# A two-layer adaLN block: ScalarE instead of VectorE scales the rows of layer 1's attention norm

### What is the reference?

```python
x = L0_attn_x                                   # (32, 256, 128)
...                                             # layer 0: attention, then fp4 feed-forward
h = _layernorm(x, axis=-1) * (1 + ca) + sa      # layer 1: the norm that the change touches
x = x + ga * _L1_attn_ref(h, ...)               # RWKV-like: two more norms, k/v/r, wkv scan, channel mix
h = _layernorm(x, axis=-1) * (1 + cb) + sb
x = x + gb * _L1_ffn_ref(h, ...)

def _layernorm(x, axis=-1, eps=1e-05):
    m = jnp.mean(x, axis=axis, keepdims=True)
    v = jnp.var(x, axis=axis, keepdims=True)
    return (x - m) / jnp.sqrt(v + eps)
```

### What was edited?

`c1n` leaves VectorE's list and enters ScalarE's, in the same four sequences. It becomes one ScalarE operation per tile of 128 rows (two per sequence), with the tile's column of factors as the scale. All other entries keep their order.

```diff
@@ ScalarE @@
+            def c1n(u):
+                scale_rows("a1", u, "x2_rows", norm[1][:, tiles(u), :])
...
             b1v(0, 3)
             weights_out(1, 0)
+            c1n(0)
             c1(0)
             b1(0, 2)
...
             c1v(1)
             b4(0, 2)
             c5s(0)
+            c1n(1)
             c1(1)
...
             c1v(2)
             c5s(1)
             b5(0, 3)
+            c1n(2)
             b1v(1, 0)
             c5m(1)
             c1(2)
...
             c1v(3)
             b1(1, 0)
             c2n(2)
+            c1n(3)
             c6(1, 0)
             c6(1, 1)
             c2(2)
@@ VectorE @@
-            def c1n(u):
-                dve.wait_ge(s_rstd["a1"], u + 1)
-                v.tensor_tensor(norm[1][:, tiles(u), :], centered_rows("x2_rows", u),
-                                rstd["a1"][:, tiles(u)].unsqueeze(2).to_broadcast([P, UT, H]), ALU.mult).then_inc(s_norm["a1"], UT)
...
             b1m(0, 2, 1)
-            c1n(0)
             b1m(0, 2, 2)
...
             b4(0, 2, 2)
-            c1n(1)
             b4q(0, 2, 0)
...
             c9(0)
-            c1n(2)
             b1n(1, 0)
...
             c6s(1, 1)
-            c1n(3)
             c4a(2, 0)
```

### What did one profiled run look like?

The page is one execution under the profiler, slowest core; times in us unless marked ns, Lnnn a source line. Parts: engine busy times, 40 slices in busy tenths (PEclk is TensorE's granted clock), DMA queues, the critical chain, the costliest instruction groups (busy, mean ns, idle before and its releaser), DMA issues. The chain is left out here.

```text
span 209.2 us, 2846 instructions; the slowest of 8 cores (207.4 to 209.2 us)
## 1 busy us (share of the span) xinstructions
PE 165.7 (79%) x816; PEld 108.0 (52%) x816; DVE 174.2 (83%) x363; ACT 135.5 (65%) x351; POOL 33.6 (16%) x52
## 2 busy tenths in 40 slices
PE   0478991885895787877794889999999689989864
PEld 0424430233153442556473667878867468768543
DVE  0677989999999999999997757975779969889991
ACT  2147398176059553486769879769899896724442
POOL 3101190000027200114300130023030101101000
PEclk9999699799999999999999999999999999999999
DMA  4879500000000000000000000000000000000101
GB/s 80 126 224 265 183 0 2 0 3 0 0 0 0 0 5 0 0 0 0 2 3 0 0 0 0 5 0 2 2 0 3 0 0 0 2 5 0 50 0 50
DMA packets 7263, 5.28 MB, mean 25 GB/s; under 512 B 1232, under 2 KB 6480, under 8 KB 7248
## 3 DMA queue, kind: packets, MB, share of 16 engines
q1 hardware_dynamic: 7248, 5.11, 9.7%
HBM read 4.58 MB, written 0.52 MB: 24 GB/s over the span
## 5 line engine op out<-in xcount | busy, mean ns | idle before, releaser
L1267 PE MATMUL ps<-wguT,hqcol 128*128 128x352 f32 x64 | 21.7, 466 | 3.1 <-ACT thr L800 1.5
L1854 DVE TENSOR_TENSOR_SCAN state<-beta,outer 128x512 f32<-128x512 f32 x16 | 18.5, 1203 | 0.1
L1650 DVE SCALAR_TENSOR_TENSOR hid<-hidcol,hid 128x704 f32<-128x704 f32 (+2 forms) x22 | 17.4, 791 | 0.7 <-ACT hidcol L728 0.2
L1267 PEld LDWEIGHTS ps<-wguT,hqcol 128*128 128x128 f32 x64 | 11.3, 190 | 9.6 <-ACT thr L800 2.0
L446 POOL TENSOR_TENSOR rstd_of_z<-squares_z,minus_half 128x2 f32<-128x2 f32 x4 | 4.4, 1104 | 46.4 <-ACT zn L599 46.4
L1187 PE MATMUL ps<-hcol,wb_rep 128*128 128x512 f32 x8 | 7.1, 1048 | 5.7 <-ACT shift_rows L587 4.4
L1244 PE MATMUL ps<-enter_and_gained_centers,x_and_x_columns 128*128 128x256 f32 x32 | 9.2, 389 | 2.5 <-ACT ucol L611 2.2
L446 POOL TENSOR_TENSOR rstd_of_f<-squares_f,minus_half 128x2 f32<-128x2 f32 x8 | 6.7, 837 | 23.1 <-ACT hq L599 23.1
L1172 PE MATMUL ps<-rope,wqk 128*64 128x512 f32 x32 | 9.5, 722 | 0.0
L1885 DVE TENSOR_TENSOR state<-state,qshare 128x1024 f32<-128x1024 f32 x8 | 9.4, 1219 | 0.0
L722 ACT ACTIVATE th<-ps 128x352 f32<-128x352 f32 x16 | 7.2, 465 | 3.2 <-PE ps L1267 3.2
(11 more groups left out here) (266 smaller groups left out, 494.6 us busy)
## 6 DMA issues: line engine op xcount, KB each, us to landing
xa<-in_x SPq DMA_DIRECT2D x2, 256.0 KB, 7.0
const<-in_const SPq DMA_DIRECT2D x1, 512.0 KB, 6.4
state<-in_wmod SPq DMA_DIRECT2D x1, 384.0 KB, 10.2
out<-xa SPq DMA_DIRECT2D x3, 128.0 KB, 1.8
outer<-in_wqk SPq DMA_DIRECT2D x1, 256.0 KB, 4.6
state<-in_wmod SPq DMA_DIRECT2D x1, 256.0 KB, 7.6
ex<-in_w_gate_up SPq DMA_DIRECT2D x2, 128.0 KB, 5.6
hid<-in_w_gate_up SPq DMA_DIRECT2D x2, 128.0 KB, 4.1
```

The costliest lines, as they stand in the source:

```text
L1267: t_.matmul(bank(f"f{l}_{'gu'[g]}{t}", u)[:, 0:I_FF], hqcol[l][:, toks(u)][:, t * P:(t + 1) * P], wguT[:, l, g, :], start=True, stop=True) ...
L1650: return v.scalar_tensor_tensor(dst, mag, low, dst, ALU.max, (ALU.add, ALU.subtract)[part])
L1854: return v.tensor_tensor_scan(state[:, m, c, :], beta[:, m, :], src, 0.0, ALU.mult, ALU.add)
```

### How long did it take before?

| | before |
|---|---|
| median of 3 runs | 210.48 us (210.36 to 211.62) |
| the profiled execution | 211.22 us, span of its slowest core 209.2 us |
| VectorE (DVE) busy | 174.2 us, 83% |
| TensorE (PE) busy | 165.7 us, 79% |
| ScalarE (ACT) busy | 135.5 us, 65% |
| GpSimd (POOL) busy | 33.6 us, 16% |
| `c1n` on VectorE | x4, 0.42 us each, starting from 98.7 to 148.5 us |

### Faster or slower?

The edit cost 1.2% of the run time.

The changed kernel takes 213.37 us (median of 4 runs, 212.97 to 214.34) against 210.95 us for the kernel before in the same comparison (median of 4, 210.36 to 211.62). The ratio is 1.012, with a 95% interval of 1.0068 to 1.0173: slower by 0.7 to 1.7%.

A forecast was written before the change was run, and what follows sets the result against it. The prediction took the engine binding beside each norm as decisive, TensorE after the first sequence and VectorE at the end. Delays of 0.9 + 0.6 + 0.8 + 0.6 = 2.9 us, discounted to 1.7 net, gave 212.2 us, range 210.2 to 213.9.

The forecast's parts named there:

- the mechanism: All four sequences: ScalarE's in-order list makes the norm late, delaying transpose and later work; 2.9 us naively, 1.7 net.
- within 1%: Whole kernel: the class of outcomes less than 1% faster or slower, given 50%, against 8% faster and 42% slower.
- the discount: Between the sequences and at the first: idle time absorbs some and VectorE gives back 0.4; 2.9 us becomes 1.7 net.
- VectorE's saved operation: First sequence: the 0.42 us operation taken from VectorE's list was to give back 0.4 us.
- The four terms: Delays by sequence: first 0.9, second 0.6, third 0.8 (TensorE idle), fourth 0.6 us (pair ahead of TensorE's weight loads).
- the loss on TensorE: Third sequence: ScalarE ends the pair at 141.65, so TensorE idles about 0.8 us before the transpose, where it binds.
- The other side: Whole kernel: delays vanish in existing waits, VectorE's saved 1.7 us pulls the feed-forward's rounding ahead; 209.2 us, no separate chance.

### Why the prediction held in its range and where its sum was off

The main cause of the slowdown is ScalarE's list, which is worked in order. In the first two sequences it reaches the norm late, behind other entries, and then waits over the transpose; in the last two any ScalarE work put at that place delays what follows. The traces show it in five gaps between fixed operations. From GpSimd's row factors to ScalarE's modulation behind the transpose ("columns"), the first three sequences lost 0.54, 0.48 and 0.40 us. From the third sequence's columns to the fourth's factors 0.12 were lost. From there to ScalarE's output of the third sequence's next norm it was 0.51. These 2.05 us are nearly all of the 2.09 us by which the stretch from layer 0's attention to the last operation grew (142.72 to 144.81 us) on cores whose clock was not disturbed.

- The direction and most of the mechanism held. The prediction said that ScalarE reaches the norm late, that the transpose and ScalarE's next entry follow late, and that in the fourth sequence the pair of operations delays TensorE's next weight loads. It forecast 212.2 us, 1.7 over 210.48. Measured were 213.37 against 210.95, 2.4 more. The likeliest class named was "within 1%", at 50%, and the measured 1.2% (0.7 to 1.7%) lies just over that bound.
- The step that failed is the discount, from 2.9 naively to 1.7 net, on the ground that "idle time between the sequences should absorb some" and that VectorE's saved operation gives back 0.4. Nothing was absorbed: 0.00 us between the second sequence's columns and the third's factors, which start 18.80 us later, and a further 0.03 lost in the last 45 us. With four VectorE operations of the old size put back, whose result nobody reads, that stretch of the changed kernel grew by only 0.09 us. In the kernel before, VectorE had been busy 11.69 of the 12 us from 93 to 105, 97%; in the changed kernel it waited there 0.60 us for ScalarE. Being busy nearly all the time didn't make it the engine that set the pace.
- The four terms were too large, 0.9, 0.6, 0.8 and 0.6 us against 0.54, 0.48, 0.52 (0.40 and the 0.12 behind it) and 0.51. So two errors partly cancelled, and that the forecast lies as near as it does is in part luck. In the first sequence the pair started 1.94 us after GpSimd's start, where VectorE's operation had started 1.23 after it (+0.71). But from there to ScalarE's next entry it took 1.11 us in place of 1.29, as the transpose starts 0.43 us after the pair, before its second half has ended. And a pair that takes 0.62 us adds only 0.50: the next operation started 0.50 us after the pair in the third sequence (140.71 to 141.21) and 0.51 in the fourth (146.72 to 147.23), and 0.51 is what the fourth lost. The Trainium skill, page "ScalarE: Activation LUTs", section "What ACT_TABLE_LOAD costs", says that activations back to back overlap by about 93 ns; the trace agrees in kind, with operations of 0.376 us that start 0.25 us apart, an overlap of about 0.12.
- For the third sequence the prediction put the loss on TensorE, idle before the transpose. TensorE did idle, 0.38 us. But another kernel left the norm on VectorE and gave ScalarE, at the same four places, a pair of operations of nearly the same size whose result nobody reads (a dead pair). There the norm was made in time, and the gap still grew by 0.48 us, of which 0.10 came back behind it. It is ScalarE's time that costs: its rows show no idle time from the feed-forward's copies to the columns.
- The same dead pair cost 0.00 us in the first and second sequences, where it fell into the 0.46 and 0.52 us that ScalarE idled before the columns. There ScalarE's time is free, and the loss is that the norm waits behind a weight copy or other sums of squares and ScalarE then waits for the transpose. With the pairs of the first, second and fourth sequences at other places of ScalarE's list, and the same work in all, 0.35, 0.37 and 0.51 us of their losses came back. About 0.30 were lost again behind the second, as the other norm's factors came later, so 0.97 of the 2.09 us came back in all.
- The other side that the prediction gave, 209.2 us, rested on VectorE's saved 1.7 us pulling the rounding ahead. With ScalarE late, VectorE's relief was worth the 0.09 us above; what it is worth with ScalarE on time was not measured.

The decisive fence is core 3 of the changed kernel in the fourth sequence, where ScalarE's pair shifts what follows, and below it the same steps of the kernel before, without the pair:

```profile
146.72 0.63 ACT L606 ACTIVATE norm<-ps,rstd_of_a 128x128 f32<-128x128 f32 x2
...
147.23 1.09 ACT L860 ACTIVATE ex<-ps 128x512 f32<-128x512 f32 x2
...
148.19 0.59 ACT L798 ACTIVATE xs<-ps,vec 128x256 f32<-128x256 f32 x1
...
148.92 0.67 PE L1360 MATMUL ps<-xs,w_mixed 128*128 128x256 f32 x2 [0.48 <-ACT xs L798]
...
150.16 0.69 DVE L1997 TENSOR_TENSOR_SCAN epst<-neg_w,ps 128x256 f32<-128x256 f32 x1 [1.00 <-PE ps L1361]
...
151.45 0.72 ACT L817 ACTIVATE ex<-wa 128x256 f32<-128x256 f32 x2 [0.70 <-issue]
```

```profile
146.40 1.08 ACT L856 ACTIVATE ex<-ps 128x512 f32<-128x512 f32 x2
...
147.35 0.59 ACT L794 ACTIVATE xs<-ps,vec 128x256 f32<-128x256 f32 x1
...
148.05 0.30 PEld L1352 LDWEIGHTS ps<-xs,w_mixed 128*128 128x128 f32 x2 [0.17 <-issue]
...
149.32 0.69 DVE L1995 TENSOR_TENSOR_SCAN epst<-neg_w,ps 128x256 f32<-128x256 f32 x1 [0.41 <-PE ps L1353]
```

TensorE's wait for ScalarE (0.48) and VectorE's for TensorE (0.41 to 1.00) are new or longer. TensorE transposes the norm made here only at 152.95, so the pair could stand later. Moved into the 0.70 us that ScalarE idles before 151.45, it cost nothing: the gap from the fourth sequence's factors to `xs` was 1.69 us, as before.

### What carries over to other kernels?

The busy share says nothing on which engine can take more work: here ScalarE, 65% busy, could take none at two of four places, and VectorE, 83% busy in the kernel before, had 0.42 us to spare at each once ScalarE ran late. Read at every place whether the engine idles, what ends that idle time, and what it does next; work that nobody waits for is free in such a gap, but work whose result the same engine waits for opens a new one. Price an added operation by the distance of starts it adds, not by its duration, and take no discount for slack unless a row shows who waits, and for whom, behind it. A new order can also cost elsewhere: what it pushes back has to be followed to the next wait.

### What did the runs show of the hardware?

The granted clock of TensorE halved for three to four microseconds on single cores, in the kernel before too. On core 1 of the changed kernel (window, length, busy time and count of PE, PEld, DVE, ACT and POOL, granted clock, DMA share, GB/s):

```profile
90.00:91.00 1.00, 0.65 (x3) 0.34 (x4) 1.00 (x2) 0.98 (x3) 0.00 (x0) 1.00 0.00 0
91.00:92.00 1.00, 1.00 (x6) 0.98 (x7) 1.00 (x2) 0.51 (x2) 0.00 (x0) 0.59 0.00 0
92.00:93.00 1.00, 1.00 (x5) 0.82 (x4) 0.93 (x4) 1.00 (x2) 0.00 (x0) 0.50 0.00 0
...
94.00:95.00 1.00, 1.00 (x5) 0.82 (x4) 1.00 (x3) 0.00 (x0) 0.00 (x0) 0.71 0.00 0
```

TensorE had idled for part of the microseconds before; the clock went to 0.50, the 1.2 GHz level, and was back at 1.00 in the microsecond from 95 us, after TensorE had been busy throughout. That core's gap from VectorE's first feed-forward normalisation to the first factors was 28.64 us in place of 27.14, and it became the slowest core, 212.6 us. The same gap was 28.60 to 28.64 on one core of eight in the kernel before, on one with VectorE's work put back, on two with ScalarE's list reordered, on three with the norm on ScalarE in the first two sequences alone, and on none with the dead pair. Each of these eight cores, and none of the other forty, shows the clock at 0.50 in this stretch. The Trainium skill, page "TensorE: Matmul & The Clock Gate", Part 1, says that the default state is throttled and activity releases it; the trace agrees in that 1.00 came back after busy stretches. Partly idle ones alone don't tell which core falls: from 102 to 105 us core 3 had TensorE busy 0.27, 0.53 and 0.67 us of each and stayed at 1.00, while core 0, with 0.34, 0.59 and 0.53 from 101 to 104, went to 0.50. Cores 0, 2 and 4 of the changed kernel had such a stretch at 104 to 107 us, and lost 0.40 to 0.55 us between the first columns and the first scan stage (7.45 to 7.60 us for 7.05). Core 2 had one more from 206 us on, and lost 0.65 us there. Whether the change makes it more frequent is open: one profile of each kernel can't tell. It bears on the time only through the slowest core.

This norm's ScalarE operation on 128x128 took 0.376 us (median) out of PSUM, and the dead pair's 0.403 out of SBUF, both into SBUF with a column as its scale. The Trainium skill, page "ScalarE: Activation LUTs", section "What ACT_TABLE_LOAD costs", gives 186 ns and 0.833 ns per element for immediate operands, and 93 ns more for each column operand. By an estimate from it that is 186 + 0.833 x 128 + 93 = 386 ns, which lies between the two.
